# A graph network's first node phase in four stages, a bias sum moved forward in the update phase, and first index columns loaded earlier

**Profiler page.** How to read it: one execution, slowest core, us unless ns; L and a number is a source line. 1 busy time by engine, 2 the same in 40 slices (tenths; PEclk the granted TensorE clock), 3 DMA queues, 4 the chain that set the end, 5 groups by cost and what they waited for, 6 DMA issues and landing times. The chain is left out here.

```text
span 13159.3 us, 269231 instructions
## 1 busy us (share of the span) xinstructions
PE 8798.5 (67%) x35997; PEld 5907.2 (45%) x35997; DVE 6404.8 (49%) x21972; ACT 1271.4 (10%) x2364; POOL 9465.0 (72%) x9975
## 2 busy tenths in 40 slices
PE   6888888777777767777765555556666665555555
PEld 5666666555555445554442222224444444222222
DVE  4444444455555566666664444444444444444444
ACT  1000001333333300000010000001000001000000
POOL 5777775677777577777747777775777775777776
PEclk5555556555555555555555555556555556555555
DMA  4333332444444211111111111111222221111111
GB/s 100 86 86 86 86 86 68 99 104 104 104 105 104 58 39 40 39 40 40 39 31 29 29 29 29 29 29 60 56 56 56 56 56 39 29 29 29 29 29 35
DMA packets 951807, 750.53 MB, mean 57 GB/s; under 512 B 651072, under 2 KB 666530, under 8 KB 950323
## 3 DMA queue, kind: packets, MB, share of 16 engines
q0 software_dynamic: 314400, 375.36, 12.6%
q1 hardware_dynamic: 616668, 361.62, 10.1%
q10 hardware_dynamic: 19512, 3.36, 0.1%
HBM read 649.93 MB, written 84.39 MB: 56 GB/s over the span
## 5 line engine op out<-in xcount | busy, mean ns | idle before, releaser
L1265 PE MATMUL PS<-arena 128*64 128x128 f32 (+2 forms) x23278 | 6137.9, 434 | 3802.6 <-DVE agg L305 1911.1
L1265 PEld LDWEIGHTS PS<-arena 128*64 128x64 f32 (+2 forms) x23278 | 3671.7, 224 | 6045.9 <-issue 3159.5
L254 POOL DMA_INDIRECT arena<-table,idxw x4992 | 4749.7, 951 | 1638.5 <-issue 1444.6
L233 POOL DMA_INDIRECT arena<-table,idxw x4833 | 4559.5, 943 | 1527.6 <-issue 1333.8
L305 DVE TENSOR_TENSOR agg<-PS,agg 64x128 f32 (+2 forms) x9825 | 2804.0, 285 | 4951.3 <-PE PS L1265 4515.5
L296 DVE TENSOR_SCALAR arena<-PS,rel 128x128 f32<-128x128 f32 x6505 | 2194.8, 338 | 25.9 <-issue 25.7
L1265 PE MATMUL PS<-W,arena 17*128 17x64 f32 (+5 forms) x5092 | 1013.1, 388 | 98.9 <-ACT arena L707 47.2
L1265 PEld LDWEIGHTS PS<-W,arena 17*128 17x128 f32 (+3 forms) x5092 | 955.5, 294 | 201.7 <-issue 146.2
L1184 DVE TENSOR_TENSOR_SCAN arena<-arena,PS 64x512 f32<-64x512 bf16 x416 | 528.8, 1271 | 587.4 <-PE PS L1439 585.7
L1265 PE MATMUL PS<-big 128*128 128x64 f32 x3328 | 769.1, 413 | 16.4 <-DMA big<-dst_term 13.7
L1265 PEld LDWEIGHTS PS<-big 128*128 128x128 f32 x3328 | 742.4, 328 | 65.5 <-issue 57.2
(11 more groups left out here) (110 smaller groups left out, 2202.4 us busy)
## 6 DMA issues: line engine op xcount, KB each, us to landing
arena<-table,idxw POOLq DMA_INDIRECT x9825
arena<-table ACTq DMA_DIRECT2D x6400, 0.2 KB
arena<-table SPq DMA_DIRECT2D x6400, 0.2 KB
arena<-ea_in SPq DMA_DIRECT2D x208, 256.0 KB, 3.0
edge_term<-arena SPq DMA_DIRECT2D x208, 256.0 KB
big<-relative SPq DMA_DIRECT2D x208, 256.0 KB
big<-dst_term SPq DMA_DIRECT2D x1664, 32.0 KB
arena<-edge_term SPq DMA_DIRECT2D x208, 256.0 KB
```

The costliest lines, as they stand in the source:

```text
L233: pool.indirect_dma_start(out=ps.msg[:, j, :], out_offset=None, in_=table[ps.k], in_offset=bass.IndirectOffsetOnAxis(ap=idxw[:, j:j + 1], ...
L254: pool.indirect_dma_start(out=ps.msg[:, j, :], out_offset=None, in_=table[ps.k], in_offset=bass.IndirectOffsetOnAxis(ap=idxw[:, j:j + 1], ...
L1265: return pe.matmul(out_, lhsT, rhs, start=start, stop=stop)
```

**Starting point.**

- median of three runs: 13141.27 us (13141.25 to 13149.95)
- profiled execution: 13161.13 us, span 13159.3 us
- GpSimd busy: 9465.0 us (72%)
- TensorE busy: 8798.5 us (67%)
- VectorE busy: 6404.8 us (49%)
- ScalarE busy: 1271.4 us (10%)
- gathers of PL0 to PL2, of PL3a to PL3c: 4992 x 951 ns, 4833 x 943 ns
- selection matrices from PSUM, from SBUF: 338 ns, 308 ns (PL1) and 296 ns (PL2)

**Computes.**

```python
edge_index = jnp.stack([src, dst])
h = jnp.maximum(_layernorm(x, axis=-1), 0.0)
x = x + _L0_gnn_ref(h, edge_attr_64, src, dst, ...)   # sum of h[src] + edge term, then relu(. @ W1 + b1) @ W2 + b2
h = jnp.maximum(_layernorm(x, axis=-1), 0.0)
x = x + _L1_gnn_ref(h, edge_index, edge_attr_16, ...) # relu([h_dst, h_src, edge] @ W_m1 + b_m1) @ W_m2, sum, update, norm
h = jnp.maximum(_layernorm(x, axis=-1), 0.0)
x = x + _L2_gnn_ref(h, src, dst, ...)                 # segment maximum
h = jnp.maximum(_layernorm(x, axis=-1), 0.0)
x = x + _L3_gnn_ref(h, src, dst, ...)                 # three layers of means over neighbours
```

**Modification.** Loop B gets four stages one turn apart. `B0` makes `Z` and `zT`, and GpSimd clears `agg` and adds the output bias to the residual (VectorE did this). `B1` makes `O` and the residual sum. `BY` norms into `h_nm`, and GpSimd copies from there into `hs` with even and odd slots, in place of one copy from `hs` to `h_nm`. `BT` makes four transposes of up to two chunks in place of seven, and takes the table product from two halves of 64 partitions, with `wab` held twice. In loop C GpSimd adds the bias sum `hb` ahead of scale, shift and residual. The first index columns of five passes are loaded ahead of the store loop of the phase before. PL1 compares with the row in PSUM in place of SBUF.

```diff
-            we_b=(128, 64), eps=(128, 1), wab=(64, 128), wc=(17, 64), wm2t=(64, 65),
+            we_b=(128, 64), eps=(128, 1), wab=(128, 128), wc=(17, 64), wm2t=(64, 65),
...
-                dve.tensor_scalar(out=S[:, j % U, :], in0=w("iota") if ps in (PL1, PL2) else iota_ps, scalar1=column[:, bass.ds(i * U + j, 1)],
+                dve.tensor_scalar(out=S[:, j % U, :], in0=w("iota") if ps is PL2 else iota_ps, scalar1=column[:, bass.ds(i * U + j, 1)],
                                   scalar2=None, op0=ALU.is_equal).then_inc(ps.s_ready, 1)
...
-        BX = Stage("bx", pe="Z O", act="zT", dve="bias x", pool="zero")
-        BY = Stage("by", pe="HT TAB", act="squared std hT tab", dve=NORM.format(""), pool="h", sp="stored")
-        C0 = Stage("c0", pe="H1T RU", act="hc hc2 agT h1T h1T2 rT rT2", pool="zero hb", on=dict(pe=AY, act=AX0))
+        B0 = Stage("b0", pe="Z", act="zT", pool="zero xb", on=dict(pe=AY, act=AX0))
+        B1 = Stage("b1", pe="O", dve="x", on=dict(dve=AX0))
+        BY = Stage("by", act="squared std", dve=NORM.format(""), pool="even odd", on=dict(act=AX1, dve=AX1))
+        BT = Stage("bt", pe="HT TAB", act="hT hT2 tab", sp="stored", on=dict(act=AY))
+        C0 = Stage("c0", pe="H1T RU", act="hc hc2 agT h1T h1T2 rT rT2", pool="zero hb", on=dict(pe=B0, act=B0, pool=B0))
         C1 = Stage("c1", pe="O", act="vsquared vstd", dve="v0 v " + NORM.format("v"), pool="scaled shifted x",
-                   on=dict(act=AX1, dve=AX0))
-        CY = Stage("cy", act="squared std", dve="sum centred sumsq var rstd normed2 normed", on=dict(act=AY, dve=AX1))
-        CT = Stage("ct", pe="HT THPH", act="hT hT2 tab", dve="diff", sp="stored")
+                   on=dict(pe=B1, act=BY, dve=B1, pool=BY))
+        CY = Stage("cy", act="squared std", dve="sum centred sumsq var rstd normed2 normed", on=dict(act=BT, dve=BY))
+        CT = Stage("ct", pe="HT THPH", act="hT hT2 tab", dve="diff", sp="stored", on=dict(pe=BT))
...
+            def first_idx(ps):
+
+                idx_in(sp, ps, 0, 0)
+                idx_in(sp, ps, 0, 1)
+
+            first_idx(PL1)
             with sp.Fori(0, NLOOP) as i:
-                BY.after(sp, i, "act.tab")
-                sp.dma_start(table_nm[1][:, nf(i)], tb2_f[:, 0:NF]).then_inc(s_tab[BY], 16)
-                sp.dma_start(dst_rows[:, bass.ds(i * C7, C7), :], n3(tb2_f[:, NF:2 * NF])).then_inc(s_tab[BY], 16)
-                sp.wait_ge(s_tab[BY], i * 32 + 32)
-                sp.sem_inc(BY.sem["sp"], 1)
+                BT.after(sp, i, "act.tab")
+                sp.dma_start(table_nm[1][:, nf(i)], tb2_f[:, 0:NF]).then_inc(s_tab[BT], 16)
+                sp.dma_start(dst_rows[:, bass.ds(i * C7, C7), :], n3(tb2_f[:, NF:2 * NF])).then_inc(s_tab[BT], 16)
+                sp.wait_ge(s_tab[BT], i * 32 + 32)
+                sp.sem_inc(BT.sem["sp"], 1)
             barrier(sp, "sp")
...
-            idx_in(sp, PL1, 0, 0)
-            idx_in(sp, PL1, 0, 1)
...
             sp.dma_start(c_deg[0:CHUNKS, :], deg_dram[0, :].rearrange("(c p) -> c p", p=P)).then_inc(s_load, 16)
+            first_idx(PL2)
             store_loop(CT, "act.tab", c_tb_f, table_nm[2], NF)
...
+            first_idx(PL3a)
             store_loop(DY, "dve.normed", hs_f, table_nm[3], NF)
...
             def idx_pass(ps):
-                idx_in(sp, ps, 0, 0)
-                idx_in(sp, ps, 0, 1)
                 row_numbers_in(sp, "sp", 0, 0)
                 row_numbers_in(sp, "sp", 1, 1)
...
+            def loop_b(k, x, v, y, t):
+                m = k - 2
+                if x:
+                    B0.after(pool, k, "pe.Z")
+                    on_pool(B0, k, "zero", pool.tensor_copy(agg[:, ncol(k)], w("zero").to_broadcast([P, NC])))
+                    on_pool(B0, k, "xb", pool.tensor_tensor(n3(x_nm[:, nf(k)]), n3(x_nm[:, nf(k)]), spread_row("b2"), ALU.add))
+                if y:
+                    hm = n3(h_nm[:, nf(m)])
+                    BY.after(pool, m, "dve.normed")
+                    if t:
+                        BT.after(pool, k - 3, "pe.HT")
+                    on_pool(BY, m, "even", pool.tensor_copy(hs[:, 0::2, :], hm[:, 0:NA // P, :]))
+                    on_pool(BY, m, "odd", pool.tensor_copy(hs[:, 1::2, :], hm[:, NA // P:C7, :]))
+
+            skewed(pool, "pool", (B0, B1, BY, BT), loop_b)
+            pool_gathers(pool, PL1, PL1.used, 4)
+            barrier(pool, "pool")
             def loop_c(k, x, v, y, t):
                 n = k - 1
                 if x:
                     C0.after(pool, k, "act.agT")
                     C0.done(pool.tensor_copy(agg[0:D, ncol(k)], w("zero")[0:D].to_broadcast([D, NC])), "pool", "zero")
+                if x:
+                    if v:
+                        C1.after(pool, n, "dve.v")
+                    C0.after(pool, k, "pool.zero")
+                    C0.done(pool.tensor_tensor(c_hb, n3(h_nm[:, nf(k)]), spread_row("bu2"), ALU.add), "pool", "hb")
                 if v:
+                    C0.after(pool, k if x else n, "pool.hb")
                     C1.after(pool, n, "dve.vnormed")
                     on_pool(C1, n, "scaled", pool.tensor_tensor(c_vn, c_vn, spread_row("gamma"), ALU.mult))
                     on_pool(C1, n, "shifted", pool.tensor_tensor(c_vn, c_vn, spread_row("beta"), ALU.add))
                     on_pool(C1, n, "x", pool.tensor_tensor(x_nm[:, nf(n)], c_vn_f, x_nm[:, nf(n)], ALU.add))
-                if x:
-                    if v:
-                        C1.after(pool, n, "dve.v")
-                    C0.done(pool.tensor_tensor(c_hb, n3(h_nm[:, nf(k)]), spread_row("bu2"), ALU.add), "pool", "hb")
 
...
-            def loop_b(k, x, y):
-                m = k - 1
+            def split_copy(lp, i, name, dst, b, *waits, **kw):
+
+                copy(lp, i, name, dst[:, 0:NB], bank(b, NB), *waits, **kw)
+                if "bias" in kw:
+                    kw = dict(kw, bias=kw["bias"][0:D])
+                copy(lp, i, name + "2", dst[0:D, NB:NA], bank(b, NA - NB, NB, D), **kw)
+
+            def loop_b(k, x, v, y, t):
+                n, m, r = k - 1, k - 2, k - 3
+                if t:
+                    split_copy(BT, r, "hT", hT, 5, "pe.HT", "pe.TAB<")
                 if y:
                     copy(BY, m, "squared", sq_f, xc_f, "dve.centred", func=ACT.Square)
+                if x:
+                    if v:
+                        B1.after(act, n, "pe.O")
+                    copy(B0, k, "zT", zT, bank(2, NC), "pe.Z", func=ACT.Relu, bias=w("b1"))
+                if y:
                     copy(BY, m, "std", stat[:, 3], stat[:, 2], "dve.var", func=ACT.Sqrt)
-                if x:
-                    copy(BX, k, "zT", zT, bank(2, NC), "pe.Z", "pe.O<", func=ACT.Relu, bias=w("b1"))
-                if y:
-                    copy(BY, m, "hT", hT[0:D], bank(5, NC, rows=D), "pe.HT", "pe.TAB<")
-                    copy(BY, m, "tab", tb2.rearrange("p h c f -> p c h f"),
+                if t:
+                    copy(BT, r, "tab", tb2.rearrange("p h c f -> p c h f"),
                          bank(0, NC).rearrange("p (c h f) -> p c h f", c=C7, h=2), "pe.TAB", "sp.stored<")
 
-            skewed(act, "act", (BX, BY), loop_b)
+            skewed(act, "act", (B0, B1, BY, BT), loop_b)
...
-            def loop_b(k, x, y):
-                m = k - 1
+            def loop_b(k, x, v, y, t):
+                n, m = k - 1, k - 2
                 if y:
                     norm_centre(BY, m, n3(x_nm[:, nf(m)]))
+                if v:
+                    xn = x_nm[:, nf(n)]
+                    B0.after(dve, n, "pool.xb")
+                    B1.after(dve, n, "pe.O")
+                    chain(B1, n, "x", dve.tensor_tensor(xn, bank(4, NF), xn, ALU.add))
+                if y:
                     norm_var(BY, m)
-                    BY.after(dve, m, "pe.HT<", "pool.h<")
-                    norm_scale(BY, m, hs)
-                if x:
-                    xk = x_nm[:, nf(k)]
-                    chain(BX, k, "bias", dve.tensor_tensor(n3(xk), n3(xk), bcast("b2"), ALU.add))
-                    BX.after(dve, k, "pe.O")
-                    chain(BX, k, "x", dve.tensor_tensor(xk, bank(4, NF), xk, ALU.add))
-
-            skewed(dve, "dve", (BX, BY), loop_b)
+                    norm_scale(BY, m, n3(h_nm[:, nf(m)]))
+
+            skewed(dve, "dve", (B0, B1, BY, BT), loop_b)
...
+            setup(dve.tensor_copy(iota_ps, w("iota")))
...
+            def pair_transposes(dst_bank, src):
+
+                hold(pe)
+                for c in range(C7 // 2):
+                    pe.transpose(bank(dst_bank, P, c * P), src[:, c * 2 * D:(c + 1) * 2 * D], w("ident"))
+                return pe.transpose(bank(dst_bank, P, NB, D), src[:, NF - D:NF], w("ident"))
+
+            def loop_b(k, x, v, y, t):
+                n, r = k - 1, k - 3
+                if t:
+                    BY.after(pe, r, "pool.odd")
+                    BT.after(pe, r, "act.hT2<")
+                    BT.done(pair_transposes(5, hs_f), "pe", "HT")
```

(77 more changed lines are left out.)

**Predicted.** Outside the node phases GpSimd, which issues the row gathers, was taken to bind. Savings of 14 (operand), 23 (bias sum), 12 (index columns) and 0 (first node phase) sum to 49 us, giving 13,092 us, range 13,060 to 13,120.

**Outcome.** New time over old: 0.9984, so close to no change.

The changed kernel took 13120.53 us (median of 18 runs, 13112.09 to 13130.07) against 13142.8 us for the kernel before (18 runs, 13134.43 to 13153.22): a ratio of 0.9984 (95% interval 0.9978 to 0.9990), 22 us or 0.16% faster. Forecast were 13,092 us and 49 us; the result lies half a microsecond above the range. The profiled execution took 13124.0 us. That of the kernel before, 13161.13 us, lay 18 us above its median, so the two traces differ by 37 us where the medians differ by 22.

The account below looks back on a forecast made before the run.

Parts of the forecast that it names:

- bias sum of the update phase: Update phase: with GpSimd's sum ahead, VectorE's 2.41 us wait goes; 1.8 us saved in each of 13 turns, 23 us.
- early index columns: At five pass starts: loading the first index columns early saves 4.1 us at pass two, about 2.5 elsewhere, together 12 us.
- operand of pass two: Second pass: VectorE's compare row in SBUF slows GpSimd's gathers by 13 ns each; reading it from PSUM saves 14 us.
- first node phase: First node phase: new turns sum to about 8.1 us at high clock, 11.6 at low; gain 0, within 30 either way.

**Why the forecast was too large.**

The main cause of the measured outcome is the bias sum of the update phase: put ahead alone it took 13.8 us out of that phase in the trace, and the kernel was 17 us faster (13125.1 against 13141.9 us, by the interval of the ratio 4 to 28 us). By the traces the early index columns add 8.4 us and the compare row in PSUM 5.7; each alone was timed 14 and 6 us faster, with intervals that reach to no difference. The four-stage first phase, the largest part of the change, gives nothing: by the traces it costs 1 to 9 us. The parts sum to between -19 and -27 us; measured were -22. The timings of the four parts alone sum to -34 us, each with some 12 us either way, so it is the traces that give the split, with one execution for each.

The forecast of 49 us was a sum of four terms. Two were much too large, by 9 us (bias sum) and 8 us (operand).

- **The operand of pass two, forecast 14 us, measured 5.7.** By its ratio the step that failed furthest. The forecast held the compare row in SBUF to be the cause of pass two's slower gathers, 1428 in 1800 us against pass one's 1443, and took 14 of the 22 us between them. The mechanism was right in kind: with the compare row in SBUF a gather takes 1.2517 us, with it in PSUM 1.2483. But the size was read from one execution, whose pass two took 2095.8 us. In three other traces with the same pass it took 2082.2 to 2084.2 us, with 1437 or 1438 gathers; with the row in PSUM 2077.5 us when that was the one edit, and 2080.3 in the changed kernel. So some twelve of the sixteen microseconds by which the traces before and after differ there did not recur. A sign was there: the profiled execution was 20 us slower than the median that stood beside it. The Trainium skill's page "SBUF — State Buffer" (Who interferes with whom) says that VectorE's `tensor_scalar`, which the comparison is, can enter modes that take the ports it shares with GpSimd. The traces agree in direction, with 3.5 ns a gather; whether the comparison ran in such a mode no run here shows.

- **The bias sum of the update phase, forecast 23 us, measured 13.8.** The forecast: GpSimd reaches the sum too late, VectorE waits 2.41 us a turn for it, and without that wait a turn ends 1.8 us sooner, on VectorE's own work or TensorE's chain. That VectorE waited for the sum, and that it would not after, was right. The failed step is that nothing would take the wait's place: the turn went from 11.69 to about 10.8 us, not 9.9. Of the 2.41 us, 0.51 stayed as VectorE's own step to the next turn, and 0.56 came back as a wait for a standard deviation that ScalarE takes behind two other copies. Another 0.38 came back in VectorE's centring (1.00 us instead of 0.62), beside which GpSimd's clearing now runs. By the traces it waits for that clearing: in the full pipeline of the changed kernel every centring that begins while the clearing runs ends 0.48 us after it, and in the four traces with the old order, where GpSimd runs nothing at that time, each takes 0.62 or 0.63 us. The same section of the Trainium skill has it that a VectorE instruction with two SBUF inputs contends with a GpSimd instruction that reads SBUF; the centring agrees with it. Taking waits out one at a time did not shorten the turn: with the difference of the projections moved behind the norm it was 11.24 us, with the standard deviation taken early 11.41, as two products of the norm grew to 1.98 and 1.62 us from 1.29. In nearly all turns of both, centring began while the moved bias sum itself ran, ended 0.48 us after it, and took 1.47 and about 1.2 us. Which of two ends the turn of 10.8 us, the loop through TensorE's products or VectorE's work beside GpSimd, stays open: with the standard deviation early VectorE's wait moved to TensorE's product (1.11 us), with the difference moved no such wait was left.

- **The early index columns, forecast 12 us, measured 8.4.** A first gather starts 1.0 to 1.5 us after its barrier with the columns long in place, for which the forecast left too little: it took 12 of the 14 us that lay between barrier and gather at the five starts, 4.1 us at one and about 2.5 at the others.

- **The first node phase, forecast 0 within 30 us either way, measured 1 to 9 us longer.** The reason given held: transposes, hidden product, output product, residual, norm and GpSimd's copies form one loop, so four stages do not overlap what matters. Turns take about 10.3 us, between the forecast's 8.1 at the high level of the clock and 11.6 at the low one, with TensorE idle 2.4 to 3.3 us in each and a granted clock of 0.67. In the old phase they took 9.5 us on the mean. With the output product put ahead of the hidden product on TensorE and GpSimd's copies put first, turns stayed at 10.3 us, since ScalarE copied the hidden product ahead of the standard deviation. With ScalarE's order changed as well, turns took 6.93 us, the phase 127.6 us instead of 165.3 (163.8 in another kernel with this first phase on the same chip), and the kernel's ratio to the one before fell from 0.9984 to 0.9957. So the order within the engines held the four-stage phase at its turn; other orders in the old two-stage phase were not run.

**What to carry to other kernels.**

Before a difference of one per cent between two stretches of one trace is turned into a gain, compare the profiled execution's time with the median: where it lies well above, the stretch may be its own, and a second trace of the same kernel shows it. A stage added to a software pipeline did nothing here until each engine's program order let the loop skip the work moved out; write the loop down through every engine's order, ScalarE's too, before counting. When a wait goes, subtract from it the next wait on the same engine and what the moved instruction, or the one that now stands in its old place, collides with.

**What the runs showed of the hardware.**

The same code took different times from one execution to the next in short phases: the one after PL3a 93.2 to 101.8 us and the one after PL3b 107.9 to 118.2 us in six traces, alike but for the index load. The granted clock rises within such a phase, and not in the same turn: the products of a turn after PL3a took 6.64, 5.20 and then 3.58 us in the kernel before, 5.68 and then 3.58 in the changed one. In the kernel before the granted clock of the three stretches of 20 us from 8881 us on was 0.50, 0.89 and 1.00. Why pass two had fewer gathers throughout one execution, with the same instructions, stays open. In the first node phase a shorter loop came with a higher clock: with 2.2 or 0.5 us of TensorE idle in turn instead of 2.4 to 3.3, the granted clock of the window, a mean of its two levels 0.50 and 1.00 (1.2 and 2.4 GHz), was 0.81 instead of 0.67. In the full pipeline of the update phase VectorE's centring, which reads two operands from SBUF and takes 0.62 us alone, ended 0.48 us after the GpSimd step that ran when it began, whether that was a clearing of 0.92 us or a sum of 1.13 us.
